# Exchanging the places of output projection, query projection and score tile in an attention's fixed order

## Chip, cores and metric

The kernel runs on one core of a Trainium2 chip. The metric is the device time of one execution in microseconds; the median of three runs stands for a kernel.

## The reference

One decoder layer on x of 4 batches, 512 tokens and 256 features: a latent attention (32 heads; queries and keys of 128 + 64 features, values of 128), then a feed-forward part that has itself a grouped attention (32 query heads of 64, 8 key/value heads) and a mixture of 16 experts. The change touches both attentions. What matters of them:

```python
scores = (einsum('bqhd,bkhd->bhqk', q_pass, k_pass) + einsum('bqhd,bkd->bhqk', q_rot, k_rot)) * scale
scores = where(causal, scores, finfo.min)
p = softmax(scores, axis=-1)
out = einsum('bhqk,bkhd->bqhd', p, v).reshape(B, S, NH * DV)
x = x + out @ o_w
...
o = einsum('bhqk,bkhd->bqhd', attn, v).reshape(B, S, NHEADS * HEAD_DIM)
x = x + o @ wo
```

## The kernel before

Both attentions are built by one function, `attention`; names begin with la_ in the latent and with ga_ in the grouped one. A batch's 32 heads are four rounds of 8 heads, 16 rounds in all: 15 run in a loop on every engine and the last is written out without next queries. Each engine has its own instruction list, fixed by hand, and waits on semaphores.

A round is written as eight positions, k = 3 to 10 (`SLOTS`); positions 8 to 10 work on the first heads of the next round. At position k TensorE (`slot` of the tensor block) does, in this order: score tile 1 of head k, turn (transpose) unit 0 of the probabilities of head k - 2, score tile 2, turn unit 1, turn a unit of queries (`turn_queries`, L660), turn unit 2, project a unit of queries for the next round (`project`, L646), score tile 0 of the next head (`scores`, L676; `s.ahead`), and at odd k apply the probabilities of a pair of heads to the values (`apply_pair`, L709). Query projection, query turn and scores have three-pass or five-pass products, since operands are split into a high and a low part.

Twice in a round, at k = 6 and k = 10 (`Slot.out`), four heads are projected out: `project_out` (L723) multiplies ot_hi and ot_lo by the output weights, 24 matmuls of 256 columns in two halves of 12. Both halves write the same PSUM bank, ps_o; each half covers two of the four blocks of 128 tokens. The waits are:

```python
pe.wait_ge(o_lo_done, pairs + (2 * c + 2 + 1))
pe.wait_ge(added, pairs + (2 * c + half + 1))
```

The first is for ot_lo (`values_lo`, L919, VectorE), the second for the addition of the half before into x_res (`add_out`, L924, VectorE), which frees the bank.

VectorE's list at position k: mask and row maximum of score tile 1 (`mask_and_max`, L902), reciprocal of the sums, at even k ot_lo, mask of tile 2, copy of the turned unit 1 (L915), qt_lo (`queries_lo`, L892), the rotation of a projected query unit (`rotate`, L881 and L885), mask of tile 0 of the next head. The two additions stand among these: the first behind the copy, the second behind the rotation. The mask of a tile releases the PSUM bank of the score tile after next, and the exponentials of ScalarE (L805), behind which ScalarE has its copies of turned probabilities (L814) and of turned queries (L796, qt_hi). qt_lo is computed from qt_hi, and at k = 3 and 7 the score tile of the next head waits for it, as it is the first of four heads whose queries are then complete. GpSimd adds the rotated halves (L597, L601) and scales the probabilities (L614).

Of the kernel before, what the change touches and what calls it, by code (L numbers as in the profile page):

```python
# [486 lines left out]
def attention(nc, sems, a, t, x_res, ident, mask):  # L487
# [6 lines left out]
    with ExitStack() as ctx:  # L494
# [140 lines left out]
        def _(pe):  # L635
# [27 lines left out]
            def scores(k, n, heads, heads4, rounds16, loads):  # L663

                if n == 0 and k % 4 == 0:
                    pe.wait_ge(q_lo_done, heads + (k + 4 + 1))
                    if not latent:
                        pe.wait_ge(k_loaded[k // 4 % 2], rounds16 + 16 * (k // BODY + 1))
                    elif k == BODY:
                        pe.wait_ge(k_loaded[0], loads)  # L670
                pe.wait_ge(masked, heads4 + (4 * k + 3 + n))
                for q, col in SCORE_UNITS[n]:
                    nk = P * (q + 1)
                    for m, (which, slot) in enumerate(a.s_passes):
                        qt = (qt_hi, qt_lo)[which]
                        last = nc.tensor.matmul(ps_s[(3 * k + n) % 2][:, col:col + nk], qt[:, k % BODY, P * q:P * q + P],  # L676
                                                keys[k // 4 % KV][:, slot, 0:nk], start=(m == 0), stop=(m == len(a.s_passes) - 1))
                last.then_inc(scored, 1)
# [35 lines left out]
            def project_out(c, half, r, pairs):  # L714

                pe.wait_ge(o_lo_done, pairs + (2 * c + 2 + 1))
                pe.wait_ge(added, pairs + (2 * c + half + 1))
                for t in range(2):
                    j = 2 * half + t
                    n = 0  # L720
                    for e in range(2):
                        for ot, wt in ((ot_hi, 0), (ot_hi, 1), (ot_lo, 0)):
                            last = nc.tensor.matmul(ps_o[:, D * t:D * t + D], ot[e][:, P * j:P * j + P],  # L723
                                                    out_w[wt][:, r, 2 * c + e, :], start=(n == 0), stop=(n == 5))
                            n += 1
                last.then_inc(out_done, 1)
# [7 lines left out]
            def slot(s, k, r, nxt, loads, unit, heads, heads2, heads4, pairs, rounds16, batches16):  # L734
                if s.scores:
                    scores(k, 1, heads, heads4, rounds16, loads)
                if s.turns:
                    turn_probs(k - 2, 0, heads, heads2)
                if s.scores:
                    scores(k, 2, heads, heads4, rounds16, loads)  # L740
                if s.turns:
                    turn_probs(k - 2, 1, heads, heads2)
                if s.turned_unit is not None:
                    turn_queries(s.turned_unit, unit)
                if s.out is not None:
                    project_out(s.out, 0, r, pairs)
                if s.turns:
                    turn_probs(k - 2, 2, heads, heads2)
                if s.unit is not None:
                    project(s.unit, unit, nxt, loads if s.unit == 0 else None)  # L750
                if s.out is not None:
                    project_out(s.out, 1, r, pairs)
                if s.ahead:
                    scores(k + 1, 0, heads, heads4, rounds16, loads)
                if s.applies:
                    apply_pair(k - 2, heads, heads2, pairs, rounds16, batches16)

# [105 lines left out]
        def _(dve):  # L863
# [57 lines left out]
            def add_out(c, half, b, pairs):  # L921
                dve.wait_ge(out_done, pairs + (2 * c + half + 1 + 2))
                xb = x_res[:].rearrange("p (b g t) d -> p b g (t d)", b=B, g=2)[:, b, half, :]
                nc.vector.tensor_tensor(xb, ps_o[:], xb, ALU.add).then_inc(added, 1)  # L924
# [8 lines left out]
            def slot(s, k, b, unit, heads, heads3, pairs):  # L933
                if s.scores:
                    mask_and_max(k, 1, heads3)
                if s.inverse:
                    invert(k - 1, heads)
                if s.pair is not None:
                    values_lo(s.pair, pairs)
                if s.scores:  # L940
                    mask_and_max(k, 2, heads3)
                if s.turns:
                    copy_turned(k - 2, heads3)
                if s.out is not None:
                    add_out(s.out, 0, b, pairs)
                if s.turned_unit is not None:
                    queries_lo(s.turned_unit, unit)
                if s.unit is not None:
                    rotate(s.unit, unit)
                if s.out is not None:  # L950
                    add_out(s.out, 1, b, pairs)
                if s.ahead:
                    mask_and_max(k + 1, 0, heads3)

            mask_and_max(BODY, 0, -3 * BODY)
            for k in FIRST_SLOTS:
# [973 lines left out]
```

## Time and profile before

| | us |
|---|---|
| median of 3 runs (2414.58 to 2415.23) | 2414.75 |
| profiled execution, its own time | 2413.81 |
| span of the profiled execution | 2412.1 |
| TensorE busy | 2107.4 (87%) |
| VectorE busy | 1493.9 (62%) |
| ScalarE busy | 1249.5 (52%) |
| GpSimd busy | 1057.2 (44%) |

The span is the time between the first and the last instruction of the program. Busy shares are means over stages with different limits: weight preparation, latent attention, inputs of the grouped attention, grouped attention, routing and experts. Matmuls are pipelined and the ends of their rows are modelled: for the loss of a wait on TensorE it is better to compare starts. In a timeline row the bracket gives the engine's idle time before the instruction and what released it.

### The profile page before, as it was taken

What the parts mean: (1) busy time and instruction counts of PE and PEld (TensorE: products, weight loads), DVE (VectorE), ACT (ScalarE), POOL (GpSimd) and SP (SyncE); (2) the same over time, 40 slices, a digit from 0 to 9 for tenths busy, and PEclk for the clock granted to TensorE, in tenths of its full rate; (3) what the DMA queues carried; (4) which work ended last, traced back from release to release, by engine and by line L of the source; (5) the groups of instructions that cost most, each with busy time, mean ns of one, the idle gap of its engine ahead of it and who ended that gap; (6) DMA issues with size and microseconds to landing.
All of it is one profiled execution on the core that took longest, in us unless ns stands there. A gap on an engine that the chain in (4) does not pass through costs nothing. (4 is left out here: it accounts for less than half of the span.)

```text
span 2412.1 us, 48898 instructions
## 1 busy us (share of the span) xinstructions
PE 2107.4 (87%) x13270; PEld 1644.3 (68%) x13271; DVE 1493.9 (62%) x4550; ACT 1249.5 (52%) x3671; POOL 1057.2 (44%) x1612
## 2 busy tenths in 40 slices
PE   7669999999999999956689999999999997469993
PEld 4447877787787778745467777777777775447772
DVE  2366666666666666647666676667666774933335
ACT  2236665666666566633356565666655664223331
POOL 0133443444444344426455555555555553056661
PEclk9969999999999999987799999999999998589996
DMA  7240000000000000024600100000010013222225
GB/s 197 59 124 1 0 0 24 0 0 13 11 0 0 22 2 0 13 105 153 223 27 16 35 13 15 17 33 17 13 33 17 13 34 121 95 90 89 87 87 200
DMA packets 76477, 120.66 MB, mean 50 GB/s; under 512 B 12753, under 2 KB 55506, under 8 KB 75410
## 3 DMA queue, kind: packets, MB, share of 16 engines
q1 hardware_dynamic: 68850, 99.45, 13.0%
q0 software_dynamic: 7584, 20.72, 2.7%
q8 instruction: 17, 0.28, 0.0%
q14 instruction: 26, 0.21, 0.0%
HBM read 80.95 MB, written 39.19 MB: 50 GB/s over the span
## 5 line engine op out<-in xcount | busy, mean ns | idle before, releaser
L614 POOL TENSOR_SCALAR la_probs<-la_probs,la_inverse 128x512 f32<-128x512 f32 (+3 forms) x512 | 264.3, 537 | 372.5 <-DVE la_inverse L910 372.5
L614 POOL TENSOR_SCALAR ga_probs<-ga_probs,ga_inverse 128x512 f32<-128x512 f32 (+3 forms) x512 | 264.4, 538 | 250.6 <-DVE ga_inverse L910 248.3
L902 DVE CUSTOM_DVE_ANT_0 la_probs<-la_ps_s,mask 128x512 f32<-128x512 f32 (+3 forms) x512 | 240.4, 489 | 204.2 <-PE la_ps_s L676 193.3
L805 ACT ACTIVATE ga_probs<-ga_probs,ga_neg_max 128x512 f32<-128x512 f32 (+3 forms) x512 | 284.9, 557 | 123.6 <-DVE ga_neg_max L902 123.5
L902 DVE CUSTOM_DVE_ANT_0 ga_probs<-ga_ps_s,mask 128x512 f32<-128x512 f32 (+3 forms) x512 | 235.3, 485 | 164.8 <-PE ga_ps_s L676 163.9
L805 ACT ACTIVATE la_probs<-la_probs,la_neg_max 128x512 f32<-128x512 f32 (+3 forms) x512 | 285.7, 558 | 69.4 <-DVE la_neg_max L902 69.3
L676 PE MATMUL la_ps_s<-la_keys,la_qt_hi 128*128 128x512 f32 (+3 forms) x1024 | 259.8, 341 | 9.1 <-DMA la_keys<-scratch_lk 4.8
L601 POOL TENSOR_TENSOR ga_q_tok<-ga_rot_a,ga_rot_b 128x512 f32<-128x512 f32 x128 | 163.9, 1280 | 150.8 <-DVE ga_rot_b L885 150.8
L691 PE MATMUL ga_ps_t<-ident,ga_probs 128*128 128x128 f32 x1280 | 207.8, 277 | 2.0 <-ACT ga_probs_t L814 0.9
L676 PE MATMUL ga_ps_s<-ga_keys,ga_qt_hi 128*128 128x512 f32 (+3 forms) x512 | 182.0, 368 | 30.8 <-DVE ga_neg_max L902 15.8
L691 PE MATMUL la_ps_t<-ident,la_probs 128*128 128x128 f32 x1280 | 202.1, 273 | 1.8 <-POOL la_probs L614 0.8
L676 PEld LDWEIGHTS la_ps_s<-la_keys,la_qt_hi 128*128 128x128 f32 x1024 | 163.7, 190 | 41.7 <-issue 27.0
L676 PE MATMUL la_ps_s<-la_keys,la_qt_lo 128*128 128x512 f32 (+3 forms) x512 | 165.0, 322 | 0.0
L691 PEld LDWEIGHTS ga_ps_t<-ident,ga_probs 128*128 128x128 f32 x1280 | 148.9, 140 | 23.2 <-ACT ga_probs_t L814 10.3
L597 POOL TENSOR_TENSOR la_q_tok<-la_rot_a,la_rot_b 128x256 f32<-128x256 f32 x128 | 94.0, 734 | 158.5 <-DVE la_rot_b L885 158.5
L676 PE MATMUL ga_ps_s<-ga_keys,ga_qt_lo 128*128 128x512 f32 (+3 forms) x512 | 159.7, 325 | 0.0
L691 PEld LDWEIGHTS la_ps_t<-ident,la_probs 128*128 128x128 f32 x1280 | 152.8, 140 | 8.2 <-POOL la_probs L614 1.4
L709 PE MATMUL ga_ps_v<-ga_probs_t,ga_values 128*64 128x512 f32 (+3 forms) x1024 | 152.0, 439 | 6.6 <-ACT ga_probs_t L814 4.8
L709 PE MATMUL la_ps_v<-la_probs_t,la_values 128*64 128x512 f32 (+3 forms) x1024 | 153.6, 442 | 1.5 <-ACT la_probs_t L814 1.5
L676 PEld LDWEIGHTS ga_ps_s<-ga_keys,ga_qt_hi 128*128 128x128 f32 x512 | 97.7, 191 | 65.0 <-DVE ga_neg_max L902 31.2
L814 ACT ACTIVATE ga_probs_t<-ga_ps_t 128x512 f32<-128x512 f32 (+1 forms) x256 | 122.7, 479 | 33.8 <-PE ga_ps_t L691 33.7
L814 ACT ACTIVATE la_probs_t<-la_ps_t 128x512 f32<-128x512 f32 (+1 forms) x256 | 123.5, 482 | 29.5 <-PE la_ps_t L691 29.5
(294 smaller groups left out, 5343.9 us busy)
## 6 DMA issues: line engine op xcount, KB each, us to landing
ga_keys<-scratch_fk SPq DMA_DIRECT2D x34, 256.0 KB, 2.6
scratch_fk<-w SPq DMA_DIRECT2D x8, 1024.0 KB, 4.6
w_lo<-in_L_ffn_w SPq DMA_DIRECT2D x8, 1024.0 KB, 11.1
w_lo<-scratch_expert_rows SPq DMA_DIRECT2D x3, 2048.0 KB, 12.6
ga_q_src<-scratch_fq SPq DMA_DIRECT2D x5, 1024.0 KB, 4.8
ga_values<-scratch_fv SPq DMA_DIRECT2D x34, 128.0 KB, 2.0
lw_raw_o<-in_L_attn_o_w SPq DMA_DIRECT2D x8, 512.0 KB, 7.2
scratch_fv<-fi_v_tok SPq DMA_DIRECT2D x4, 1024.0 KB, 4.5
```

Of the source, the lines that this page charges most:

```text
L597: last = nc.gpsimd.tensor_tensor(q_tok[u % Q_RING][:, :, 64:P], rot_a[u % 2][:], rot_b[:], ALU.add)
L601: last = nc.gpsimd.tensor_tensor(q_tok[u % Q_RING][:].rearrange("p h (o n) -> p h o n", o=2), twice(rot_a[u % 2]), twice(rot_b), ALU.add)
L614: last = nc.gpsimd.tensor_scalar(pr, pr, inverse[k % P_RING][:, c:c + 1], 1.0, ALU.mult, ALU.mult)
L676: last = nc.tensor.matmul(ps_s[(3 * k + n) % 2][:, col:col + nk], qt[:, k % BODY, P * q:P * q + P], keys[k // 4 % KV][:, slot, 0:nk], star ...
L691: last = nc.tensor.transpose(ps_t[(3 * k + n) % 2][:, col + P * (q - j):col + P * (q - j) + P], probs[k % P_RING][:, P_OFF[q] + P * j:P_OF ...
L709: last = nc.tensor.matmul(ps_v[64 * e:64 * e + 64, P * j:S], values[c][:, j, :], probs_t[e][:, PT_OFF[j]:PT_OFF[j] + n], start=(j == 0), s ...
L805: last = nc.scalar.activation(pr, pr, ACT.Exp, scale=-1.0, bias=neg_max[k % P_RING][:, q:q + 1], accum_out=total[k % P_RING][:, SUM_COL[q] ...
L814: nc.scalar.activation(probs_t[k % 2][:, PT_OFF[j]:PT_OFF[j] + m], ps_t[(3 * k + n) % 2][:, 0:m], ACT.Copy)\
L902: nc.vector.tensor_tensor_reduce(out=probs[k % P_RING][:, P_OFF[q]:P_OFF[q] + nk], in0=ps_s[(3 * k + n) % 2][:, col:col + nk], in1=mask[:, ...
```

## The change

At positions 6 and 10 the first half of the output projection moves from behind the query turn to behind the query projection, and the second half from before the next head's first score tile to behind it. VectorE's additions follow: the first behind the rotation, the second behind the mask of that tile. The same code builds both attentions.

```diff
@@ tensor block, slot
                 if s.turned_unit is not None:
                     turn_queries(s.turned_unit, unit)
-                if s.out is not None:
-                    project_out(s.out, 0, r, pairs)
                 if s.turns:
                     turn_probs(k - 2, 2, heads, heads2)
                 if s.unit is not None:
                     project(s.unit, unit, nxt, loads if s.unit == 0 else None)
                 if s.out is not None:
-                    project_out(s.out, 1, r, pairs)
+                    project_out(s.out, 0, r, pairs)
                 if s.ahead:
                     scores(k + 1, 0, heads, heads4, rounds16, loads)
+                if s.out is not None:
+                    project_out(s.out, 1, r, pairs)
@@ vector block, slot
                 if s.turns:
                     copy_turned(k - 2, heads3)
-                if s.out is not None:
-                    add_out(s.out, 0, b, pairs)
                 if s.turned_unit is not None:
                     queries_lo(s.turned_unit, unit)
                 if s.unit is not None:
                     rotate(s.unit, unit)
                 if s.out is not None:
-                    add_out(s.out, 1, b, pairs)
+                    add_out(s.out, 0, b, pairs)
                 if s.ahead:
                     mask_and_max(k + 1, 0, heads3)
+                if s.out is not None:
+                    add_out(s.out, 1, b, pairs)
```

TensorE, grouped attention, position 6 of a looped round, before, from the last matmul of the first half to the second half (brackets are the semaphores waited for: added counts the additions, o_lo_done the ot_lo):

```order
L723 MATMUL ga_ps_o<-wqo_hi,ga_ot_lo 128x256
L688 REGISTER_ALU
L691 MATMUL ga_ps_t<-ident,ga_probs 128x128 [waits ga_t_act]
L691 MATMUL ga_ps_t<-ident,ga_probs 128x128
L646 MATMUL ga_ps_q<-wqo_hi,ga_q_src 128x256 [waits ga_rope_read]
L646 MATMUL ga_ps_q<-wqo_lo,ga_q_src 128x256
L646 MATMUL ga_ps_q<-wqo_hi,ga_q_src 128x256 x2
L646 MATMUL ga_ps_q<-wqo_lo,ga_q_src 128x256
L646 MATMUL ga_ps_q<-wqo_hi,ga_q_src 128x256
L723 MATMUL ga_ps_o<-wqo_hi,ga_ot_hi 128x256 [waits ga_added,ga_o_lo_done]
```

The same stretch after the change:

```order
L723 MATMUL ga_ps_o<-wqo_hi,ga_ot_lo 128x256
L671 REGISTER_ALU
L676 MATMUL ga_ps_s<-ga_keys,ga_qt_hi 128x512 [waits ga_masked]
L676 MATMUL ga_ps_s<-ga_keys,ga_qt_lo 128x512
L723 MATMUL ga_ps_o<-wqo_hi,ga_ot_hi 128x256 [waits ga_added,ga_o_lo_done]
```

The probability turn and the query projection have left the room between the halves, and the next head's first score tile, two matmuls of 512 columns, has come into it.

VectorE, grouped attention, position 6, before, from the first addition to the second:

```order
L922 REGISTER_ALU
L924 REGISTER_ALU [waits ga_out_done]
L924 REGISTER_ALU
L924 ISA
L924 TENSOR_TENSOR x_res<-ga_ps_o,x_res 128x512
L892 TENSOR_TENSOR ga_qt_lo<-ga_ps_qt,ga_qt_hi 128x4x128 [waits ga_q_hi_done]
L881 TENSOR_TENSOR ga_rot_a<-ga_ps_q,ga_rope 128x256 [waits ga_rope_added,ga_q_done]
L884 REGISTER_ALU
L885 TENSOR_TENSOR ga_rot_b<-ga_ps_q,ga_rope 128x256 [waits ga_rope_added]
L922 REGISTER_ALU
L924 ISA [waits ga_out_done]
L924 TENSOR_TENSOR x_res<-ga_ps_o,x_res 128x512
```

The same stretch after the change:

```order
L885 TENSOR_TENSOR ga_rot_b<-ga_ps_q,ga_rope 128x256 [waits ga_rope_added]
L922 REGISTER_ALU
L924 REGISTER_ALU [waits ga_out_done]
L924 REGISTER_ALU
L924 ISA
L924 TENSOR_TENSOR x_res<-ga_ps_o,x_res 128x512
L64 REGISTER_ALU [waits ga_turned]
L902 ISA ga_probs,ga_neg_max<-ga_ps_s,mask 128x512 [waits ga_scored]
L902 ISA ga_neg_max 128x1
L922 REGISTER_ALU
L924 ISA [waits ga_out_done]
L924 TENSOR_TENSOR x_res<-ga_ps_o,x_res 128x512
```

qt_lo and the rotation now stand ahead of the first addition, and the mask of the next head's first tile ahead of the second. At position 10 it is the same, without register instructions between a wait and its addition. ScalarE, GpSimd and the DMA queues have the same lists in both kernels.

## Rows read from the trace of the kernel before

**Rows 1.** Busy time by stage: stretch, length, engines' busy us, PEclk, DMA share, GB/s.

```profile
200.00:1065.00 865.00, 842.37 (x5661) 676.66 (x5659) 564.51 (x1752) 529.25 (x1570) 351.82 (x631) 1.00 0.02 7
1225.00:2032.00 807.00, 748.81 (x5280) 580.28 (x5278) 546.43 (x1753) 487.65 (x1461) 418.75 (x636) 1.00 0.07 21
```

**Rows 2.** TensorE's waits: for whom, us in total, times, longest.

```profile
PE ga_ps_o L723 <- DVE ga_ot_lo L919: 10.6, 32, 1.4
```

**Rows 3.** Timeline of TensorE, grouped attention, positions 6 and 7: start, us, what.

```profile
1652.60 0.60 PE L660 MATMUL ga_ps_qt<-ident,ga_q_tok 128*128 128x128 f32 x4
1653.54 0.38 PE L723 MATMUL ga_ps_o<-wqo_hi,ga_ot_hi 128*128 x1 [0.34 <-DVE ga_ot_lo L919]
...
1654.94 0.28 PE L723 MATMUL ga_ps_o<-wqo_hi,ga_ot_lo 128*128 x1
...
1656.37 0.36 PE L723 MATMUL ga_ps_o<-wqo_hi,ga_ot_hi 128*128 x1 [0.21 <-DVE x_res L924]
...
1657.81 0.40 PE L676 MATMUL ga_ps_s<-ga_keys,ga_qt_hi 128*128 128x512 f32 x1
...
1658.28 0.22 PE L676 MATMUL ga_ps_s<-ga_keys,ga_qt_hi 128*128 128x128 f32 x1
...
1660.26 0.60 PE L660 MATMUL ga_ps_qt<-ident,ga_q_tok 128*128 128x128 f32 x4
...
1662.57 0.49 PE L676 MATMUL ga_ps_s<-ga_keys,ga_qt_hi 128*128 128x512 f32 x1 [0.62 <-DVE ga_qt_lo L892]
```

**Rows 4.** Timeline of VectorE, grouped attention, positions 6, 10 and 4.

```profile
1655.53 0.69 DVE L924 TENSOR_TENSOR x_res<-ga_ps_o,x_res 128x512 f32 x1 [1.30 <-PE ga_ps_o L723]
...
1680.60 0.69 DVE L924 TENSOR_TENSOR x_res<-ga_ps_o,x_res 128x512 f32 x1 [0.92 <-PE ga_ps_o L723]
...
1694.82 0.41 DVE L885 TENSOR_TENSOR ga_rot_b<-ga_ps_q,ga_rope 128x256 f32<-128x256 f32 x1
```

**Rows 5.** Timeline of TensorE, grouped attention, positions 10 and 3.

```profile
1678.04 0.60 PE L660 MATMUL ga_ps_qt<-ident,ga_q_tok 128*128 128x128 f32 x4
...
1680.28 0.28 PE L723 MATMUL ga_ps_o<-wqo_hi,ga_ot_lo 128*128 x1
...
1681.44 0.35 PE L723 MATMUL ga_ps_o<-wqo_hi,ga_ot_hi 128*128 x1
...
1685.27 0.60 PE L660 MATMUL ga_ps_qt<-ident,ga_q_tok 128*128 128x128 f32 x4
```

**Rows 6.** Timeline of TensorE, grouped attention, position 4, from score tile 1.

```profile
1690.55 0.33 PE L676 MATMUL ga_ps_s<-ga_keys,ga_qt_hi 128*128 128x128 f32 x1
...
1692.34 0.60 PE L660 MATMUL ga_ps_qt<-ident,ga_q_tok 128*128 128x128 f32 x4
1692.77 0.38 PE L691 MATMUL ga_ps_t<-ident,ga_probs 128*128 128x128 f32 x2
...
1693.71 0.39 PE L676 MATMUL ga_ps_s<-ga_keys,ga_qt_hi 128*128 128x512 f32 x1
```

**Rows 7.** Timeline of TensorE, latent attention, positions 6, 7, 8, 10 and 3.

```profile
659.28 0.60 PE L660 MATMUL la_ps_qt<-ident,la_q_tok 128*128 128x128 f32 x4
...
667.21 0.60 PE L660 MATMUL la_ps_qt<-ident,la_q_tok 128*128 128x128 f32 x4
...
669.30 0.72 PE L676 MATMUL la_ps_s<-la_keys,la_qt_hi 128*128 128x512 f32 x2
...
672.49 0.44 PE L676 MATMUL la_ps_s<-la_keys,la_qt_hi 128*128 128x128 f32 x2
...
674.68 0.60 PE L660 MATMUL la_ps_qt<-ident,la_q_tok 128*128 128x128 f32 x4
...
676.49 0.62 PE L676 MATMUL la_ps_s<-la_keys,la_qt_hi 128*128 128x512 f32 x2
...
686.33 0.60 PE L660 MATMUL la_ps_qt<-ident,la_q_tok 128*128 128x128 f32 x4
...
694.10 0.60 PE L660 MATMUL la_ps_qt<-ident,la_q_tok 128*128 128x128 f32 x4
```

## The prediction

> **What bounds the kernel now.** I read the stages first. Between 200 and 1065 us (the latent attention) TensorE is busy 842 of 865 us, between 1225 and 2032 us (the grouped one) 749 of 807 us, and the granted clock is 1.00 in both, the upper level, 2.4 GHz [rows 1]. The next busiest engine, VectorE, has 565 and 546 us there. So TensorE's queue sets the time in both stages, and what is worth something is a moment in which it does not dispatch. The list of waits names such a place at the moved code: in the grouped attention TensorE waits 32 times before ps_o for ot_lo, 10.6 us as the profile counts it [rows 2]. The profile counts idle time from the modelled end of the last matmul, which understates the loss. I therefore go on with the timeline and measure start to start.
>
> The unit of measure is the start of the query turn (L660) of a position to that of the next. It contains everything that moves. In the grouped attention it is 1652.60 to 1660.26 = 7.66 us from position 6 to 7, and 1678.04 to 1685.27 = 7.23 us from position 10 to 3 [rows 3, 5]. In these stand, at position 6: the first output matmul at 1653.54, held by ot_lo; the second half at 1656.37, held by the addition of the first half into x_res [rows 3]. And behind them position 7: its scores for the next head start 1662.57 - 1660.26 = 2.31 us behind the query turn, held by qt_lo [rows 3].
>
> **The change, part by part.** No instruction is added or removed, GpSimd, ScalarE and the DMA queues keep their order; TensorE and VectorE get two steps exchanged, at positions 6 and 10 of 16 rounds in each attention: 64 places, 30 in the looped rounds of each attention, the rest in its last round.
>
> 1. *The first half goes behind the query projection.* Position 4 already runs the order that 6 and 10 will have up to there: query turn at 1692.34, then probability turn and projection, next group at 1693.71, 1.37 us on, without a wait [rows 6]. The first half then takes that place at 1.37 us instead of 0.94 (1653.54 - 1652.60) [rows 3]; ot_lo, which now ends it, is done long before. Its wait costs nothing any more. What covers it is the projection; without this cover it would be back.
>
> 2. *The half itself.* From its first matmul to the next group are 1657.81 - 1656.37 = 1.44 us, 0.12 for each of 12, so its last matmul starts 1.32 us behind its first [rows 3]: at 1.37 + 1.32 = 2.69 us.
>
> 3. *The new wait.* Both halves write the bank ps_o, so the second still waits until VectorE has added the first. At position 6 the addition starts 1655.53 - 1654.94 = 0.59 us behind the last matmul, at position 10 1680.60 - 1680.28 = 0.32 us (no register instructions between wait and addition), and in both the second half starts 0.84 us behind the addition's start [rows 3, 4, 5]. That is 1.43 and 1.16 us from last matmul to the next half. What now lies between is only the next head's first score tile, 1658.28 - 1657.81 = 0.47 us in the grouped attention [rows 3]; the latent one has three matmuls of that width instead of two, some 0.71 us. So a wait of about 0.84 and 0.57 us appears in the grouped one, 0.61 and 0.33 us in the latent one, at every place. Queued behind it on TensorE are the second half and the next position; no engine but TensorE loses by it.
>
> 4. *Is VectorE free for the addition?* At position 4, in the order of the change, its last rotation starts at 1694.82, 2.48 us behind the query turn, and ends 0.41 us later, at 2.89 us [rows 4, 6]. The addition can start at 2.69 + 0.32 = 3.01 us at position 10 and 2.69 + 0.59 = 3.28 at position 6. It fits, with 0.12 and 0.39 us to spare.
>
> 5. *Grouped attention, the sum of a position.* 1.37 + 1.32 + 1.43 + 1.44 = 5.56 us to the next position's first matmul, and from there to its query turn 1692.34 - 1690.55 = 1.79 us as at position 4 [rows 6]: 7.35 us against 7.66, gain 0.31. At position 10: 0.27 less, 7.08 against 7.23, gain 0.15 [rows 5]. In this gain is a wait of the next position: its third score tile waits until VectorE has masked the first, which now stands a whole half earlier.
>
> 6. *The chain behind it.* ScalarE's exponentials of the next head start on that mask, so they start earlier too, and the query copies stand behind them. The chain from query turn to scores, now 2.31 us [rows 3], is 669.30 - 667.21 = 2.09 us in the latent attention, where nothing is late [rows 7]. I take that value: gain 0.22, and the same at position 3, behind position 10 (an estimate from this row). The bounds are 0 (ScalarE is late for another reason) and 0.44 a round.
>
> Grouped attention: -(0.31 + 0.15 + 0.44) = -0.90 us a round.
>
> 7. *Latent attention.* Position 8 has the order here: the first half comes at 676.49 - 674.68 = 1.81 us; 1.81 + 1.32 + 1.43 + 1.44 = 6.00, and 674.68 - 672.49 = 2.19 us to the query turn: 8.19 us against 667.21 - 659.28 = 7.93; at position 10, 7.92 against 694.10 - 686.33 = 7.77 [rows 7]. I take the addition's delays from the grouped one. Its three-matmul tile stands within the wait. Loss 0.26 + 0.15 = 0.41 us a round, as here there was no wait at the second half and none for a mask that could be won back.
>
> 8. *Last round.* It projects no queries; its position 6 had the two halves almost against each other, and gets the score tile (0.47 and about 0.71 us, with 0.12 us each for the handover) into a wait that is there already: about -1.4 us for both.
>
> Sum: 15 x (0.41 - 0.90) = -7.4, and -1.4: **-8.8 us**. On the profiled execution's own 2413.81 us that is 2405.0; the median of the runs is 0.94 us above it, so 2405.9, say **2406 us**, 0.36% faster.
>
> At step 3 a rule speaks against the change. What the rows show is a wait that grows: of the 1.43 us at position 6 in the grouped attention, 0.12 us of handover and 1693.71 - 1692.77 = 0.94 us of turn and projection are covered now, so 0.37 us are lost [rows 6]; after the change the cover is 0.12 + 0.47 and 0.84 us are lost. The Trainium skill (Perfetto Trace Analysis, Optimizing Tensor Performance) wants independent matmul groups to rotate through PSUM banks, so that evacuating one overlaps the next; two halves in one bank break that, and the less stands between them the worse. By that rule alone the change only exposes more evacuation and comes out slower, as it would in C below, where nothing pays for it.
>
> **The rivals** (the forecast is A).
>
> - *The mask and the chain gain nothing* (B): step 6 gives 0 since the query copies are late for another reason. Then 15 x 0.44 = 6.6 us stay away: 2412.6 us. For it: such a chain looks the same whatever its first link. Against: only the grouped attention has the 0.22 us.
> - *Slower, the gap ahead of the first half is TensorE's own* (C). Two or three register instructions stand between wait and first matmul there, and they move along. The gap is 0.94 - 0.43 = 0.51 us at position 6 (from the turn to the next group without a wait are 1692.77 - 1692.34 = 0.43 us [rows 6]). If they, and not ot_lo, make it, step 1 wins nothing. With 0.51 as the bound for each of the four places of a round it costs up to 2.04 x 15 = 30.6 us: 2436.5. The sign turns from 8.8 / 15 = 0.6 us a round. Against it: the row names ot_lo [rows 3], and elsewhere such instructions run ahead unseen.
> - *Slower, VectorE late at the addition* (D). The spare time in step 4 is only 0.12 us. One more 128x512 instruction of 0.69 us [rows 4] ahead of it would cost 0.57 + 0.30 us a round and the chain's 0.44: +19.7, 2425.6 us. Against: position 4 shows its queue.
> - *More gain* (E): the register instructions at position 6 run before the wait, or less of the wait shows: 0.27 us at 30 places, -8.1: 2397.8 us.
>
> **How the numbers follow.** A measurement of this kernel can tell about 0.2%, 4.8 us. Forecast 0.60, B 0.16, E 0.14, C 0.05, D 0.05. The range goes from a little beyond E to B: 2396 to 2413. Faster by over 0.2%: the forecast, E and a little of B, 0.77; within 0.2%: most of B, 0.13; slower: C, D, 0.10.
>
> **What would show it.** In the changed trace: no wait for ot_lo ahead of ps_o; instead 60 waits for x_res, near 0.84 and 0.57 us in the grouped attention measured start to start; grouped positions 6 to 7 of 7.35 us, 10 to 3 of 7.08; latent 8.19 and 7.92; chain near 2.1 us in the grouped one; a grouped round 0.9 us shorter, a latent one 0.4 us longer; clock 1.00 in both. An addition that starts later than 0.59 us behind the last matmul would show D, a gap before the first half C, a chain still at 2.3 us B. The forecast is wrong if the latent stage does not get longer or the grouped one not shorter.

## The result, and the profile after

The changed kernel takes **2400.26 us** (median of 4 runs, 2397.15 to 2401.42) beside 2414.99 for the kernel before (4 runs, 2414.58 to 2417.10): ratio 0.9935, 95% interval 0.9918 to 0.9952, **14.7 us or 0.6% faster**. The forecast was 2406, 8.8 us faster. A second set of five runs gave 2401.29, 14.1 us faster, ratio 0.9943 (0.9929 to 0.9956). The profiled execution took 2400.63 us, its span is 2398.9.

The busy time by stage in the changed kernel, in the columns of [rows 1]:

```profile
200.00:1065.00 865.00, 840.00 (x5666) 674.09 (x5664) 562.35 (x1752) 531.11 (x1572) 352.44 (x633) 1.00 0.02 7
1225.00:2032.00 807.00, 739.41 (x5334) 586.17 (x5333) 554.09 (x1780) 500.74 (x1497) 425.90 (x650) 0.99 0.09 26
```

TensorE still sets the time, at the upper clock. The first row is what it was. The second can't be read against [rows 1] directly: the grouped attention now ends at 2016 us, so the stretch reaches into the router behind it (54 matmul records more). First to last instruction of a stage says it better: the latent attention goes from 888.9 to 890.0 us, the grouped one from 828.9 to 813.1, and everything else together from 694.3 to 695.9.

TensorE's waits at the moved code (for whom, us in total, times, longest); to be read against [rows 2]:

```profile
PE ga_ps_o L723 <- DVE x_res L924: 17.6, 32, 0.9
PE la_ps_o L723 <- DVE x_res L924: 10.0, 32, 0.9
PE ga_ps_o L723 <- DVE ga_ot_lo L919: 1.4, 1, 1.4
```

The 32 waits for ot_lo are one, and in each attention there are 32 for x_res, the first addition (before, the grouped attention had 17 of those, 4.7 us together). Counted this way the grouped attention has lost time, 19.0 us against 10.6 + 4.7. It gained 15.8. The list counts from modelled ends and knows nothing of what is saved elsewhere, so the places are read start to start. TensorE in the grouped attention, positions 6 and 7, as in [rows 3]:

```profile
1648.18 0.60 PE L660 MATMUL ga_ps_qt<-ident,ga_q_tok 128*128 128x128 f32 x4
...
1649.55 0.28 PE L723 MATMUL ga_ps_o<-wqo_hi,ga_ot_hi 128*128 x1
...
1650.80 0.28 PE L723 MATMUL ga_ps_o<-wqo_hi,ga_ot_lo 128*128 x1
1650.91 0.40 PE L676 MATMUL ga_ps_s<-ga_keys,ga_qt_hi 128*128 128x512 f32 x1
...
1652.22 0.36 PE L723 MATMUL ga_ps_o<-wqo_hi,ga_ot_hi 128*128 x1 [0.68 <-DVE x_res L924]
...
1653.72 0.22 PE L676 MATMUL ga_ps_s<-ga_keys,ga_qt_hi 128*128 128x128 f32 x1
...
1655.41 0.60 PE L660 MATMUL ga_ps_qt<-ident,ga_q_tok 128*128 128x128 f32 x4
...
1657.59 0.49 PE L676 MATMUL ga_ps_s<-ga_keys,ga_qt_hi 128*128 128x512 f32 x1 [0.66 <-DVE ga_qt_lo L892]
```

The first half starts 1649.55 - 1648.18 = 1.37 us behind the query turn, with no wait. From its last matmul to the second half are 1.42 us, of which the score tile covers 0.47. The position is 1655.41 - 1648.18 = 7.22 us long (by unrounded times), it was 7.66. Piece by piece: the half starts 0.43 us later and takes 0.15 less, the score tile (0.47) now lies inside the wait, and from the next score tile (1653.72) to the query turn are 1.69 us where there were 1660.26 - 1658.28 = 1.98, as the third tile no longer waits for a late mask; the second half itself takes 0.06 more. The chain behind it, query turn to scores, is 2.18 us, it was 2.31.

VectorE at the same place, to be read against [rows 4]:

```profile
1650.66 0.41 DVE L885 TENSOR_TENSOR ga_rot_b<-ga_ps_q,ga_rope 128x256 f32<-128x256 f32 x1
1651.39 0.69 DVE L924 TENSOR_TENSOR x_res<-ga_ps_o,x_res 128x512 f32 x1 [0.31 <-PE ga_ps_o L723]
1651.99 0.68 DVE L902 CUSTOM_DVE_ANT_0 ga_probs<-ga_ps_s,mask 128x512 f32<-128x512 f32 x1
...
1654.04 0.69 DVE L924 TENSOR_TENSOR x_res<-ga_ps_o,x_res 128x512 f32 x1 [1.36 <-PE ga_ps_o L723]
```

It is free 0.32 us before the addition: the rotation ends at 1651.07, the addition starts 1651.39 - 1650.80 = 0.59 us behind the last matmul, and 1652.22 - 1651.39 = 0.83 us later the second half starts. The mask of the next head's first tile now stands between the additions.

Position 10 on TensorE, answering to [rows 5]:

```profile
1673.06 0.60 PE L660 MATMUL ga_ps_qt<-ident,ga_q_tok 128*128 128x128 f32 x4
...
1675.68 0.28 PE L723 MATMUL ga_ps_o<-wqo_hi,ga_ot_lo 128*128 x1
...
1676.83 0.36 PE L723 MATMUL ga_ps_o<-wqo_hi,ga_ot_hi 128*128 x1 [0.41 <-DVE x_res L924]
...
1680.01 0.60 PE L660 MATMUL ga_ps_qt<-ident,ga_q_tok 128*128 128x128 f32 x4
```

1.15 us from last matmul to second half, 6.95 us for the position, it was 7.23. In the latent attention, answering to [rows 7]; the first row is of the kernel before:

```profile
660.08 0.38 PE L723 MATMUL la_ps_o<-vohi,la_ot_hi 128*128 x1 [0.20 <-DVE la_ot_lo L919]
```

```profile
662.01 0.60 PE L660 MATMUL la_ps_qt<-ident,la_q_tok 128*128 128x128 f32 x4
...
663.82 0.28 PE L723 MATMUL la_ps_o<-vohi,la_ot_hi 128*128 x1
...
666.54 0.36 PE L723 MATMUL la_ps_o<-vohi,la_ot_hi 128*128 x1 [0.43 <-DVE x_res L924]
...
670.13 0.60 PE L660 MATMUL la_ps_qt<-ident,la_q_tok 128*128 128x128 f32 x4
```

Position 6 is 8.12 us long, it was 7.93; position 10 is 7.85, it was 7.77. The projection is longer here, so the first half starts 663.82 - 662.01 = 1.81 us behind the query turn instead of 660.08 - 659.28 = 0.80, 1.01 later, and the tile inside the wait gives back only 0.71. No wait for a mask was there to be won back. So the latent attention pays and the grouped one earns. A round goes from 54.0 to 54.23 us in the latent and from 50.55 to 49.58 us in the grouped attention.

**The account**, of the two profiled executions. Grouped: -14.5 us in the 15 looped rounds (0.97 each), -1.1 in the last round and -0.25 ahead of the loop, where executions of one order differ by as much: -15.8 us. Latent: 15 x 0.25 - 0.94 for the last round = +2.8 us, and 1.75 us less because one round of the execution before had a hiccup (last section): +1.1. The stages that the change doesn't touch differ by +1.6 us; over all kernels of this study they scatter between 693.7 and 697.4. The sum is the 13.2 us between the two.

### The profile page after: what moved, and what is told of

Same layout as the page of the kernel before. It is cut to its first block and busy times, and to the rows that moved or that the text cites. A ratio compares the mean times of both kernels' runs of the same rounds, so it can differ in the third digit from the quotient of the medians.

```text
span 2398.9 us, 48898 instructions
## 1 busy us (share of the span) xinstructions
PE 2085.3 (87%) x13270; PEld 1638.0 (68%) x13271; DVE 1490.0 (62%) x4550; ACT 1254.7 (52%) x3671; POOL 1056.7 (44%) x1612
## 5 line engine op out<-in xcount | busy, mean ns | idle before, releaser
L902 DVE CUSTOM_DVE_ANT_0 la_probs<-la_ps_s,mask 128x512 f32<-128x512 f32 (+3 forms) x512 | 240.2, 488 | 209.0 <-PE la_ps_s L676 201.7
L902 DVE CUSTOM_DVE_ANT_0 ga_probs<-ga_ps_s,mask 128x512 f32<-128x512 f32 (+3 forms) x512 | 236.2, 485 | 166.6 <-PE ga_ps_s L676 165.4
L676 PE MATMUL la_ps_s<-la_keys,la_qt_hi 128*128 128x512 f32 (+3 forms) x1024 | 260.3, 342 | 10.6 <-DMA la_keys<-scratch_lk 4.9
L676 PE MATMUL ga_ps_s<-ga_keys,ga_qt_hi 128*128 128x512 f32 (+3 forms) x512 | 181.6, 367 | 36.0 <-DVE ga_qt_lo L892 20.1
L676 PEld LDWEIGHTS la_ps_s<-la_keys,la_qt_hi 128*128 128x128 f32 x1024 | 161.4, 190 | 42.8 <-issue 31.0
L676 PE MATMUL la_ps_s<-la_keys,la_qt_lo 128*128 128x512 f32 (+3 forms) x512 | 165.1, 322 | 0.0
L676 PE MATMUL ga_ps_s<-ga_keys,ga_qt_lo 128*128 128x512 f32 (+3 forms) x512 | 163.0, 325 | 0.0
L676 PEld LDWEIGHTS ga_ps_s<-ga_keys,ga_qt_hi 128*128 128x128 f32 x512 | 97.7, 191 | 63.4 <-issue 35.8
```

The source lines that it names most:

```text
L902: nc.vector.tensor_tensor_reduce(out=probs[k % P_RING][:, P_OFF[q]:P_OFF[q] + nk], in0=ps_s[(3 * k + n) % 2][:, col:col + nk], in1=mask[:, ...
```

## The experiments

My theory: TensorE alone sets the time; a place costs what TensorE does not dispatch there; the order of the change exposes the addition's round trip (about 1.43 and 1.16 us) behind one score tile only, but has no ot_lo wait, an earlier mask and an earlier chain, which pays in the grouped attention alone. The rivals: the gap ahead of the first half is TensorE's own (C), the mask and the chain gain nothing (B), and VectorE comes late to the addition (D). All times are medians, each beside the kernel before on the same chip (its medians: 2413.9 to 2415.4). In the diffs, against the changed kernel, P0 and P1 stand for the lines of project_out with half 0 and 1, A0 and A1 for those of add_out.

| kernel | us | against before | ratio (95%) | latent 6 / 10 | grouped 6 / 10 |
|---|---|---|---|---|---|
| before | | | | 7.93 / 7.77 | 7.66 / 7.23 |
| the change | 2400.26 | -14.7 | 0.9935 (0.9918 to 0.9952) | 8.12 / 7.85 | 7.22 / 6.95 |
| only_grouped | 2397.78 | -17.3 | 0.9926 (0.9913 to 0.9940) | 7.92 / 7.78 | as the change |
| only_latent | 2418.16 | +3.1 | 1.0013 (1.0004 to 1.0022) | 8.12 / 7.85 | as before |
| mask_last | 2440.34 | +25.3 | 1.0101 (1.0086 to 1.0117) | 8.58 / 8.20 | 7.98 / 7.59 |
| half_add | 2384.45 | -30.6 | 0.9874 (0.9859 to 0.9889) | 7.85 / 7.58 | 6.95 / 6.67 |
| second_only | 2392.49 | -21.4 | 0.9909 (0.9892 to 0.9925) | 7.87 / 7.77 | 6.97 / 6.85 |
| turn_first | 2383.16 | -30.8 | 0.9867 (0.9851 to 0.9884) | 7.66 / 7.56 | 6.95 / 6.64 |
| first_only | 2449.84 | +35.9 | 1.0148 (1.0131 to 1.0165) | 8.84 / 8.56 | 8.02 / 7.61 |
| next_position | 2377.13 | -36.8 | 0.9847 (0.9831 to 0.9863) | 7.40 / 7.85 | 6.33 / 6.95 |
| combined | 2366.87 | -48.5 | 0.9801 (0.9788 to 0.9815) | 7.40 / 7.55 | 6.35 / 6.63 |
| add_behind_mask | 2478.21 | +62.9 | one run | 9.33 / 9.33 | 8.23 / 8.17 |

The last two columns are the lengths of positions 6 and 10 on TensorE, query turn to query turn, in us; from round to round they differ by up to 0.05, in turn_first and first_only by up to 0.1.

**The change in one attention alone** (only_grouped, only_latent). Both loops keep both orders under a condition on the attention; for only_grouped, and the same for the additions (only_latent has the conditions exchanged):

```
+ if s.out is not None and latent: P0      # as before, ahead of turn 2
  turn_probs(k - 2, 2, ...); project(...)
+ if s.out is not None and latent: P1
+ if s.out is not None and not latent: P0  # as the change
  scores(k + 1, 0, ...)
+ if s.out is not None and not latent: P1
```

> The change made in the grouped attention alone; the latent one keeps the order of before. Theory (the grouped attention gains 0.97 us in each of 15 looped rounds and some 1.2 us in the last one, as the two traces show): some 15.8 us less than before, 2399 us; grouped rounds of 49.6 us, latent ones of 54.0. Rival (half of the difference lies in the stages around the attentions or in chance, as the latent stage alone should have cost more than it did): less than 12 us gained, above 2403 us.

> The change made in the latent attention alone. Theory (the growing wait on x_res costs 0.25 us a round, no wait of the score mask is there to be won back, and the last round gives 0.5 us): some 3.2 us slower than before, 2418 us; latent rounds of 54.23 us, grouped ones of 50.55. Rival (the change gains in the latent attention as well): below 2414 us.

Measured 2397.78 and 2418.16. The signs are as expected (the interval of only_latent excludes 1), and its positions are those of the changed kernel to 0.01 us. -17.3 and +3.1 make -14.2, so the two parts add up to the whole. Made in the grouped attention alone, the change is worth more than in both.

**What the mask's place is worth** (mask_last). Between the additions of the change stands the mask of the next head's first tile. Here both additions come first, as in the kernel before:

```
  A0
- if s.ahead: mask_and_max(k + 1, 0, heads3)
  A1
+ if s.ahead: mask_and_max(k + 1, 0, heads3)
```

> The changed kernel, but VectorE adds the second half before it masks the next head's first score tile; TensorE's order stays that of the change. Theory (the mask that now stands ahead of the second half is what shortens the next position, and ScalarE's chain hangs on it): the third score tile of the next position waits for it, some 0.7 and 0.6 us at positions 6 and 10 in the grouped attention, 0.45 and 0.35 us in the latent one, and the grouped chain from query turn to scores goes back from 2.18 to 2.32 us: 25 + 12 = 37 us slower than the changed kernel, 2437 us. Rival (the place of the mask does not matter, only the wait for ot_lo did): 2400 us.

Measured 2440.34, 40 us above the change. TensorE's waits for the mask, this kernel, then the changed one (there 15.9 us):

```profile
PE ga_ps_s L676 <- DVE ga_neg_max L902: 29.6, 64, 1.6
```

```profile
PE ga_ps_s L676 <- DVE ga_neg_max L902: 15.9, 33, 1.6
```

Thirty-one waits more, with 32 places in the grouped attention. The row of one of them, on TensorE at the end of a position 6 (the next head's third score tile), between its query turn and the next:

```profile
1675.36 0.60 PE L660 MATMUL ga_ps_qt<-ident,ga_q_tok 128*128 128x128 f32 x4
...
1682.56 0.39 PE L676 MATMUL ga_ps_s<-ga_keys,ga_qt_hi 128*128 128x256 f32 x1 [0.49 <-DVE ga_neg_max L902]
1683.34 0.60 PE L660 MATMUL ga_ps_qt<-ident,ga_q_tok 128*128 128x128 f32 x4
```

7.98 us instead of 7.22. Behind that second query turn ScalarE's query copy and the scores come late again:

```profile
1684.12 0.58 ACT L796 ACTIVATE ga_qt_hi<-ga_ps_qt 128x512 fp32r<-128x512 f32 x1
...
1685.65 0.49 PE L676 MATMUL ga_ps_s<-ga_keys,ga_qt_hi 128*128 128x512 f32 x1 [0.61 <-DVE ga_qt_lo L892]
```

The chain is 1685.65 - 1683.34 = 2.31 us, as in the kernel before (2.18 in the changed one), with TensorE's order unchanged. So the mask's place makes both the wait and the chain, and this refutes B in both halves. The latent attention loses too (8.58 and 8.20 us). What the tile's place on TensorE is worth without its mask's is read against first_only below, which has the same VectorE order: 10.6 us, against 50.6 with both.

**Is the wait the addition's length?** (half_add). Each addition takes only the first 256 of its 512 columns, so this kernel leaves half of the output projection out of x:

```
- xb = x_res[:].rearrange(...)[:, b, half, :]
- nc.vector.tensor_tensor(xb, ps_o[:], xb, ALU.add)
+ xb = x_res[:].rearrange(...)[:, b, half, 0:D]
+ nc.vector.tensor_tensor(xb, ps_o[:, 0:D], xb, ALU.add)
```

> The changed kernel, but each addition takes only the first 256 of the bank's 512 columns, so half of the output projection is left out of x. Theory (TensorE pays for the wait on x_res one to one, and the addition is part of it): the wait at 60 places is shorter by the difference of a 512 and a 256 column instruction, about 0.28 us (0.69 against some 0.41 us): 60 x 0.28 = 17 us less than the changed kernel, 2383 us. Rival (something else ends the wait soon after, the score tile or the mask): less than 8 us gained, above 2392 us.

Measured 2384.45. The shorter first addition at a position 6, between the last matmul of the first half and the second half, and TensorE's waits for it:

```profile
1637.60 0.28 PE L723 MATMUL ga_ps_o<-wqo_hi,ga_ot_lo 128*128 x1
...
1638.19 0.42 DVE L924 TENSOR_TENSOR x_res<-ga_ps_o,x_res 128x256 f32 x1 [0.36 <-PE ga_ps_o L723]
...
1638.76 0.36 PE L723 MATMUL ga_ps_o<-wqo_hi,ga_ot_hi 128*128 x1 [0.40 <-DVE x_res L924]
```

```profile
PE ga_ps_o L723 <- DVE x_res L924: 6.7, 16, 0.6
PE la_ps_o L723 <- DVE x_res L924: 3.1, 16, 0.6
```

0.69 us have become 0.42, 0.27 less; the addition still starts 0.59 us behind the last matmul, the second half follows it after 0.57 instead of 0.83, and all four positions are 0.27 us shorter (6.95 from 7.22, and so on). 4 x 15 x 0.27 = 16.2 us; against before it is 15.9 us better than the change. VectorE's addition is paid for one to one at all four positions. Position 10 no longer shows a wait at all in the list, yet became as much shorter as position 6: the idle column doesn't show the last of a loss.

**Each half's move alone** (second_only, first_only). second_only leaves the first half where it was before, ahead of the last probability turn, and has only the score tile between; first_only moves both halves behind the projection but leaves them against each other:

```
# second_only                    # first_only
+ P0                               turn_probs(k - 2, 2, ...); project(...)
  turn_probs(k - 2, 2, ...)        P0
  project(...)                   - scores(k + 1, 0, ...)
- P0                               P1
  scores(k + 1, 0, ...); P1      + scores(k + 1, 0, ...)
```

> Only the second half is moved (behind the next head's first score tile, its addition behind that tile's mask); the first half stays behind the query turn as before. Theory (walked through from the rows of both traces: the wait for ot_lo comes back, the wait on x_res goes, since probability turn, projection and score tile all lie between the halves): positions 6 and 10 take 7.06 and 6.95 us in the grouped attention (7.22 and 6.95 in the changed kernel), 8.00 and 7.89 in the latent one (8.12 and 7.85): 0.12 us a round less in the grouped one and as good as nothing in the latent one, some 2 to 4 us less than the changed kernel, 2397 us. Rival (moving the first half is what gains): slower than the changed kernel, above 2402 us.

> Only the first half is moved behind the query projection; the second half stands right behind it, ahead of the score tile, and the additions both ahead of the mask. Theory (the whole 1.43 and 1.16 us are bare, and the mask is late again): positions of 7.95 and 7.62 us in the grouped attention, 8.78 and 8.46 in the latent one, and the chain at 2.32: some 44 us slower than the changed kernel, 2444 us. Rival (the wait on x_res overlaps with a wait that is there anyway): below 2420 us.

Measured 2392.49 and 2449.84; I had expected 2397 and 2444. The waits, first of second_only, then of first_only:

```profile
PE ga_ps_o L723 <- DVE ga_ot_lo L919: 10.6, 32, 1.4
```

```profile
PE ga_ps_o L723 <- DVE x_res L924: 32.1, 32, 1.2
PE la_ps_o L723 <- DVE x_res L924: 32.1, 32, 1.2
```

The two parts are worth -21.4 and +35.9 us by themselves, which would make +14.5, not -14.7: the score tile between the halves, with its mask between the additions, is worth 21 us with turn and projection between them as well, and 51 without. Of these 51, 40 are the mask's place (mask_last). And **the first half's move loses**: with it the kernel is 6.7 us slower than without. The ot_lo wait that it removes (10.6 us in the list) was cheaper than the cover that it takes from the addition. I had this move as a gain.

Both expectations missed by some 5 us. In second_only all four positions are 0.09 to 0.13 us shorter than I had expected; the second half, no longer held, takes 1.42 us to the next group where it takes 1.50 when held. The positions alone make 15 x 0.68 = 10.2 us against the change, not 6.7. Part of the difference is a new wait: at the three changes of the batch in the grouped attention TensorE waits 4.3 us in all for the input of the query projection, a DMA (2.2 before, nothing in the change), and those rounds are some 0.7 us longer than the others. In first_only the positions are up to 0.1 us longer than expected.

**Is the gap ahead of the first half TensorE's own?** (turn_first). The first half stands behind the last probability turn but ahead of the projection:

```
  turn_probs(k - 2, 2, ...)
+ P0
  project(...)
- P0
  scores(k + 1, 0, ...); P1
```

> As second_only, but the last turn of probabilities goes ahead of the first half. Theory (the wait for ot_lo ends at the same moment, 0.94 and 0.84 us behind the query turn, and the turn of 0.14 us fills a part of it; there remain 1.39 us of work between the halves against a wait of 1.43 and 1.16): positions of 6.95 and 6.81 us in the grouped attention, 7.86 and 7.76 in the latent one: 0.76 us a round less than the changed kernel, 2389 us. Rival (the gap is TensorE's own register instructions and moves along): as second_only, 2397 us or more.

Measured 2383.16. TensorE, position 6 of the grouped attention:

```profile
1635.81 0.60 PE L660 MATMUL ga_ps_qt<-ident,ga_q_tok 128*128 128x128 f32 x4
1636.25 0.38 PE L691 MATMUL ga_ps_t<-ident,ga_probs 128*128 128x128 f32 x2
...
1636.75 0.38 PE L723 MATMUL ga_ps_o<-wqo_hi,ga_ot_hi 128*128 x1
```

A probability turn more stands ahead of the half, and it still starts 1636.75 - 1635.81 = 0.94 us behind the query turn, exactly as before [rows 3]. A gap of TensorE's own would have moved back by the turn. So the arrival of ot_lo sets the start and the turn fills the gap; C is refuted. The same holds at position 10 and in the latent attention, where second_only and turn_first start the half 0.83, 0.80 and 0.70 us behind the query turn alike. In the order of the change no part of the gap came along either, since the half starts at 1.37 us there, as position 4 said it would. I had expected 2389: three of the four positions came out 0.17 to 0.20 us shorter than that, of which 0.09 is the projection's. Behind a half instead of behind a turn it takes 0.71 us instead of 0.80 in the grouped attention, 1.15 instead of 1.24 in the latent one (last section).

**The second half a position later** (next_position). Position 6's second half goes behind the first probability turn of position 7, its addition behind the inverse there; position 10 stays:

```
+ self.late = k == 7 and not first
  turn_probs(k - 2, 0, heads, heads2)
+ if s.late: project_out(0, 1, r, pairs)
- if s.out is not None: P1
+ if s.out == 1: P1
```

> The changed kernel, but at position 6 the second half goes on behind the first probability turn of position 7, and its addition behind the masks of tile 1 and the reciprocal there; position 10 as in the change. Theory (the wait of 0.84 us in the grouped and 0.61 us in the latent attention is covered by two more pieces of work): position 6 shorter by these, 1.3 us a round with some 0.1 lost again, 18 to 20 us less than the changed kernel, 2381 us. Rival (VectorE, now late with the mask of tile 2 and the copies, gives it back in the chain of position 7): less than 8 us gained, above 2392 us.

Measured 2377.13, 22.1 us better than the change against its own kernel before. I had expected 18 to 20. The two waits that should go make 15 x (0.84 + 0.61) = 21.8 us. At position 6 no wait is left.

**VectorE late at the addition** (add_behind_mask), the mechanism of D: the mask goes ahead of the first addition as well.

```
- A0
  if s.ahead: mask_and_max(k + 1, 0, heads3)
+ A0
  A1
```

> The changed kernel, but VectorE masks the next head's first tile ahead of the first addition as well, which so starts some 0.97 and 1.24 us later at positions 6 and 10 in the grouped attention, some 1.2 and 1.47 us later in the latent one. Theory (rival D of the prediction, carried out: TensorE pays one to one for an addition that VectorE starts late): 4.9 us a round, 73 us slower than the changed kernel, 2473 us. Rival (the mask done earlier gives part of it back behind the second half): below 2455 us.

2478.21 in one run, where I had expected 2473. Its waits, and TensorE at position 6:

```profile
PE ga_ps_o L723 <- DVE x_res L924: 51.7, 32, 1.6
```

```profile
1661.52 0.36 PE L723 MATMUL ga_ps_o<-wqo_hi,ga_ot_hi 128*128 x1 [1.64 <-DVE x_res L924]
```

1.64 us of idle time at every place, where the change has 0.68 at position 6 and 0.41 at position 10 of the grouped attention. A late VectorE would look like this; in the changed kernel the addition starts 0.59 and 0.32 us behind the last matmul, so D didn't happen. One VectorE step in the wrong place would have cost five times what the change earned.

**The change once more, and the best of both** (change_again, combined). combined takes position 6 from next_position (first half as in the change, second half a position later) and position 10 from turn_first.

> The changed kernel once more, beside before on the same chip. Theory (positions 6 and 10: 7.22 and 6.95 us in the grouped attention, 8.12 and 7.85 in the latent one, last rounds 1.7 us shorter): 12 to 16 us less than before, 2400 us. Rival (the 14.7 us of the first comparison contain some 3 us of chance, as the latent stage of before once lost 1.7 us to a lower clock): 12 us or less.

> Position 6 as in next_position, position 10 as in turn_first. Theory (both waits are removed where they can be, and the two positions do not depend on each other): positions of 7.40 and 7.54 us in the latent, 6.33 and 6.64 in the grouped attention: 9.3 us less than next_position, 2368 us. Rival (VectorE or ScalarE limits the round by now): 2374 us or more.

The change once more takes 2401.29 us, 14.1 less than before, as expected. combined takes **2366.87 us** (2366.42 to 2369.70), 48.5 us faster than the kernel before and 34.4 faster than the change beside it. The wait for the addition is left once in each attention, at its very end, behind the loop; the grouped one's waits (L677, L724, L897, L907 and L929 are L676, L723, L892, L902 and L924 of the other kernels):

```profile
PE ga_ps_s L677 <- DVE ga_qt_lo L897: 17.9, 28, 1.2
PE ga_ps_s L677 <- DVE ga_neg_max L907: 15.7, 33, 1.6
...
PE ga_ps_o L724 <- DVE x_res L929: 0.9, 1, 0.9
```

What is left in the grouped attention is the chain for the queries and the mask ahead of the third score tile. Not tried: a second bank for ps_o. Nor was adding in two blocks, so that the second half's first block waits for its own columns alone: TensorE would then write one part of ps_o's bank while VectorE reads another, and no run here shows what comes of that.

## Why the prediction came out as it did

The direction and the main mechanism were right, and the time lay within the range; the size was short by 6 us, and two pieces of the reasoning were wrong behind sums that came near.

- *Step 1* (first half at 1.37 us, its wait gone): 1.37 us, no wait. But that this is a gain holds only beside the order before. second_only shows that leaving the half where it was and moving only the other saves 6.7 us more: what the move takes from the cover of the addition (turn and projection) costs more than the ot_lo wait. I had priced both sides (0.84 us of new wait in step 3, 0.43 us of later start in step 1) and never asked for the order with the one and without the other.
- *Step 2* (1.32 us from first to last matmul): 1.25. I took it from a half that starts behind a wait, whose first matmul takes some 0.08 us longer to the next; behind the projection it doesn't. The second half, held as before, takes 1.50 instead of 1.44.
- *Step 3* (1.43 and 1.16 us): 1.42 and 1.15, as said, and half_add shows that the addition in it is paid one to one.
- *Step 4* (VectorE free in time): its rotation ends 0.32 us ahead of the addition.
- *Step 5* (7.35 and 7.08 us): 7.22 and 6.95. **This is the step that was mis-sized.** 0.07 us are step 2's; 0.10 are the way from the half to the next query turn, 1.69 instead of 1.79 us, which I read at position 4 behind an apply step instead of behind a half: there the tile's first matmul takes 0.16 us to the next, here 0.06. Both are one oversight, the longer first step of some groups (last section). The second half takes 0.06 back, by the spacing of its other steps. In the latent attention these make -0.02, -0.09 and +0.05 us, with the rounding 0.07.
- *Step 6* (chain 2.09 us): 2.18, 0.14 us of gain instead of 0.22, at both places. ScalarE's rows around the query turn of position 7, at 1660.26 in the kernel before and at 1655.41 in the changed one:

```profile
1659.46 0.73 ACT L805 ACTIVATE ga_probs<-ga_probs,ga_neg_max 128x512 f32<-128x512 f32 x1 [3.11 <-DVE ga_neg_max L902]
...
1661.04 0.58 ACT L796 ACTIVATE ga_qt_hi<-ga_ps_qt 128x512 fp32r<-128x512 f32 x1
```

```profile
1656.04 0.60 ACT L796 ACTIVATE ga_qt_hi<-ga_ps_qt 128x512 fp32r<-128x512 f32 x1
...
1656.68 0.69 DVE L892 TENSOR_TENSOR ga_qt_lo<-ga_ps_qt,ga_qt_hi 128x512 fp32r<-128x512 f32 x1 [0.24 <-ACT ga_qt_hi L796]
```

  Before, ScalarE had waited 3.11 us for the mask, and the query copy came 1661.04 - 1660.26 = 0.78 us behind the query turn. Now the big exponential is done long before, and the copy comes at 0.63. In the changed kernel's latent attention, behind its query turn at 670.13, it is released by the turn itself, 0.64 us behind it:

```profile
670.77 0.60 ACT L796 ACTIVATE la_qt_hi<-la_ps_qt 128x512 fp32r<-128x512 f32 x1 [0.26 <-PE la_ps_qt L660]
...
671.40 0.69 DVE L892 TENSOR_TENSOR la_qt_lo<-la_ps_qt,la_qt_hi 128x512 fp32r<-128x512 f32 x1 [0.32 <-ACT la_qt_hi L796]
...
672.22 0.73 PE L676 MATMUL la_ps_s<-la_keys,la_qt_hi 128*128 128x512 f32 x2
```

  So nothing is late in the grouped chain any more, and the whole 0.15 us of lateness is won. What I had wrong is the length that I borrowed: link by link, turn to copy is 0.63 us in the grouped and 0.64 in the latent attention, copy to qt_lo 0.64 and 0.63, but qt_lo to scores 1657.59 - 1656.68 = 0.91 and 672.22 - 671.40 = 0.82. The last link differs by 0.09 us; why stays open. The chain did start from the mask, as mask_last shows, so B is wrong in both halves.
- *Step 7* (latent +0.26 and +0.15): +0.19 and +0.08, by the 0.07 us of step 5. only_latent confirms the sign.
- *Step 8* (-1.4 us): -1.1 and -0.9, about -2.0.

By rounds, that is 15 x (-0.97 + 0.25) - 2.0 = -12.8 us instead of -8.8; the mis-sized blocks (step 5) make -6, the chain (step 6) gives 2.4 back, the last rounds make -0.6. The remaining 2 us up to the measured 14.7 are within its interval, about 4 us either way; no run assigns them.

E, more gain, had two mechanisms, and neither is the one found: the addition starts 0.59 us behind the last matmul at position 6 as it did, and the whole wait shows.

The rule of the Trainium skill (Perfetto Trace Analysis, Optimizing Tensor Performance) to rotate independent matmul groups through PSUM banks was said to speak against the change. The runs show the part of it that holds: with the halves against each other in one bank (first_only) the waits are 32.1 us in each attention, and the kernel is 10.6 us slower than with the tile between them and the same VectorE order (mask_last); with turn, projection and tile between them (second_only) it is 21.4 us faster than before. By the rule alone the change should have lost, as it leaves less cover than the kernel before. It gained, since the earlier mask and the tile's time outweigh that. With one bank for both halves, independent work of the length of the round trip did the same service (combined).

## What to carry to other kernels

When a group of matmuls must wait until another engine has emptied its bank, price the round trip once, start to start (here 1.15 to 1.43 us from last matmul to next matmul, 0.69 of it the addition), and then count for every order what independent work stands inside it; price each half of a move alone, as one may pay for the other. A tile that is put earlier on TensorE gains only if its consumer goes earlier on its own engine as well: here that was worth 40 us. And when the length of a chain or a group is borrowed from another place, compare it link by link: the chain's last link was 0.09 us longer here, and what stands ahead of a group changed its length by up to 0.10.

## What the runs showed of the hardware

*The first matmul of a group can be slower, and the spacing of the rest differs.* A step is the time from one matmul's start to the next one's. Twelve equal matmuls of the first half, behind the projection's equal ones, take 1.25 us from first to last start; the second half, held by the addition, takes 1653.60 - 1652.22 = 1.38, and its first step is 0.20 us instead of 0.11. The same 0.20 stands without a wait at the first projection matmul behind a turn, and not when the projection follows a half (turn_first). The first step of the 128-column score tile is 1690.71 - 1690.55 = 0.16 us behind an apply step (position 4 of the kernel before) and 1653.78 - 1653.72 = 0.06 behind a half, without a wait in either. The other steps are 0.114 us in one half and 0.118 in another, at the same granted clock and for the same instructions; what decides that stays open.

*Register instructions behind a wait are seen, ahead of it not.* At position 6 the addition starts 0.59 us behind the last matmul, at position 10, where no register instruction stands between wait and addition, 0.32 us, before and after the change alike. The second addition of position 6, with one such instruction between, starts at 0.43 us (by unrounded times; 1653.60 to 1654.04).

*One wait can cost a stretch at the lower clock.* In the execution before, at one of three changes of the batch in the latent attention, TensorE waits 1.70 us for the keys; behind it the applying matmuls take 4.06 us, where they take 2.37 otherwise. TensorE's timeline and the stretches around it (granted clock is the third number from the end):

```profile
832.80 0.72 PE L676 MATMUL la_ps_s<-la_keys,la_qt_hi 128*128 128x512 f32 x2 [1.70 <-DMA la_keys<-scratch_lk]
...
833.68 4.06 PE L709 MATMUL la_ps_v<-la_probs_t,la_values 128*64 128x512 f32 x16
```

```profile
825.00:835.00 10.00, 8.30 (x53) 6.28 (x53) 6.31 (x19) 3.98 (x12) 3.52 (x6) 0.96 0.16 52
835.00:840.00 5.00, 5.00 (x33) 3.45 (x30) 1.01 (x6) 2.11 (x6) 0.00 (x0) 0.74 0.00 0
```

The clock fell from the upper level (2.4 GHz) to the lower (1.2 GHz) and back, and the round took 57.2 instead of 55.45 us. The profiled execution of the change had the same wait (1.62 us) and kept its clock. Seven others of this study (only_grouped, only_latent, mask_last, half_add, turn_first, next_position, change_again) lost it once, each behind one of the three waits; the four left kept it. The length of the wait alone doesn't decide: clocks fell behind waits of 1.67 to 1.81 us and stayed behind waits of 1.47 to 1.73. Within one order it changes from one execution to the next (the change and change_again), costs 1.5 to 2 us, and can account for part of the scatter between kernels whose positions agree to 0.01 us. What decides it stays open.
